# Attention values with their denominators in one product, a deeper pipeline, and keys laid into blocks by DMA

**Profiler page.** How to read it: one execution, slowest core, us unless ns; L and a number is a source line. 1 busy time by engine, 2 the same in 40 slices (tenths; PEclk the granted TensorE clock), 3 DMA queues, 4 the chain that set the end, 5 groups by cost and what they waited for, 6 DMA issues and landing times.

```text
span 1596.1 us, 37412 instructions
## 1 busy us (share of the span) xinstructions
PE 1430.6 (90%) x12154; PEld 1034.8 (65%) x12200; DVE 1367.2 (86%) x2651; ACT 1156.3 (72%) x2168; POOL 1025.9 (64%) x1210
## 2 busy tenths in 40 slices
PE   4899999999999999999999999999938888899998
PEld 3667776777677677767776777677623443566665
DVE  4888888888888888888888888888858999778887
ACT  5777777777777777777777777777637665677876
POOL 6677777777677767676767676767539884233332
PEclk8999999999999999999999999999979999999999
DMA  4011111111111100111111101110014331154444
GB/s 134 21 34 34 42 39 32 32 42 39 32 32 42 39 32 32 42 39 32 32 42 39 32 32 42 39 32 24 21 60 133 106 107 63 58 158 153 144 146 158
DMA packets 99014, 95.68 MB, mean 60 GB/s; under 512 B 6816, under 2 KB 98720, under 8 KB 98976
## 3 DMA queue, kind: packets, MB, share of 16 engines
q1 hardware_dynamic: 98976, 95.19, 18.8%
HBM read 61.61 MB, written 33.55 MB: 60 GB/s over the span
## 4 chain that ended last, share of the span: by engine, by line
PE 52%; ACT 17%; DVE 15%; issue 14%; POOL 1%; DMA 1%; ACTq 0%; SPq 0%; DVEq 0%; POOLq 0%
PE psum L869 9%; ACT kT_hi L530 9%; PE psum L792 8%; PE psum L750 8%; PE psum L898 6%; PE psum L778 6%; ACT q_ops L538 5%; PE psum L779 5%; DVE acc_max L1120 4%; DVE kT_lo L962 3%; DVE m_neg L989 3%; PE psum L668 3%; PE psum L670 3%; PE psum L669 3%; DVE v_pair L971 2%
## 5 line engine op out<-in xcount | busy, mean ns | idle before, releaser
L551 ACT ACTIVATE probs<-psum 120x512 f32<-120x512 f32 x512 | 297.4, 594 | 191.3 <-PE psum L779 169.0
L396 POOL TENSOR_TENSOR kh_hi<-kT_hi,half_mask 128x480 fp32r<-128x480 f32 x256 | 245.0, 988 | 188.2 <-ACT kT_hi L530 188.2
L989 DVE TENSOR_REDUCE m_neg<-psum 128x4 f32<-128x480 f32 x512 | 321.7, 649 | 13.7 <-PE psum L750 3.1
L750 PE MATMUL psum<-kh_hi,q_ops 128*128 128x480 f32 x512 | 223.0, 436 | 85.8 <-DVE v_pair L971 76.4
L869 PE MATMUL psum<-xqT,w1q 128*128 (+1 forms) x978 | 249.0, 383 | 26.7 <-DVE acc_max L1120 18.3
L778 PE MATMUL psum<-q_ops,kh_hi 128*120 128x256 f32 x1024 | 270.8, 290 | 1.6 <-DVE x_max L1018 1.4
L779 PE MATMUL psum<-q_ops,kh_lo 128*120 128x256 f32 x1024 | 261.8, 281 | 0.0
L404 POOL TENSOR_TENSOR kh_lo<-kT_lo,half_mask 64x480 fp32r<-64x480 f32 x256 | 246.3, 980 | 0.0
L1003 DVE RECIPROCAL r_den<-psum 128x256 f32<-128x256 f32 x128 | 224.1, 1751 | 1.0 <-PE psum L792 1.0
L750 PEld LDWEIGHTS psum<-kh_hi,q_ops 128*128 128x128 f32 x512 | 96.9, 189 | 189.4 <-POOL kh_hi L396 92.3
L656 ACT ACTIVATE h_i<-psum,hid_bias,hid_scale 128x512 int16<-128x512 f32 x256 | 178.2, 778 | 55.6 <-PE psum L869 45.8
(11 more groups left out here) (161 smaller groups left out, 3275.5 us busy)
## 6 DMA issues: line engine op xcount, KB each, us to landing
x_t<-x_dram SPq DMA_DIRECT2D x64, 512.0 KB, 4.2
x_t<-in_x SPq DMA_DIRECT2D x64, 256.0 KB, 2.7
x_dram<-xres SPq DMA_DIRECT2D x64, 256.0 KB, 2.1
out<-y_t SPq DMA_DIRECT2D x32, 512.0 KB, 3.2
ctx_t<-in_ctx SPq DMA_DIRECT2D x64, 120.0 KB, 2.5
w_raw<-in_L_ffn_w SPq DMA_DIRECT2D x2, 1024.0 KB, 10.4
w_raw<-in_L_xattn_Wk SPq DMA_DIRECT2D x1, 256.0 KB, 3.8
w_raw<-in_L_xattn_Wv SPq DMA_DIRECT2D x1, 256.0 KB, 4.2
```

The source lines that it names most:

```text
L396: last = pool.tensor_tensor(kh_hi[:, par, c, h], kT_hi[:, c, h].bitcast(F32).unsqueeze(1).to_broadcast([P, HH, KEYS]), half_mask[:].unsque ...
L551: act.activation(probs[0:KEYS, c, hl:hl + 2], bank[B_ST[p % 2]][0:KEYS].rearrange("k (e s) -> k e s", e=2), ACT.Exp, scale=SCALE).then_inc ...
L750: pe.matmul(bank[B_S[u % 2]][:, 0:HH * KEYS], q_ops[:, par, c, h, 0, t * P:(t + 1) * P], kh_hi[:, par, c, h].rearrange("p h k -> p (h k)") ...
L989: dve.tensor_reduce(m_neg[:, par, t, h:h + 4], bank[B_S[u % 2]][:, 0:HH * KEYS].rearrange("p (h k) -> p h k", h=HH), AX.X, ALU.max, negate ...
```

**Timings so far.**

| what | value |
|---|---|
| time, median of 3 runs | 1599.49 us (1599.26 to 1599.88) |
| the profiled execution, its own time | 1597.81 us |
| its span | 1596.1 us |
| PE busy over the span | 1430.6 us (90%) |
| DVE busy | 1367.2 us (86%) |
| ACT busy | 1156.3 us (72%) |
| POOL busy | 1025.9 us (64%) |
| mean granted clock of PE | 0.985 of full speed |

**Task.**

```python
q, k, v = split(layernorm(x) @ Wq + bq), split(ctx @ Wk + bk), split(ctx @ Wv + bv)   # 16 heads of 16
P = softmax(q k^T / 4)                        # over 120 keys
x = x + tanh(g_xattn) * ((P v) @ Wo + bo)
x = x + tanh(g_ffn) * ffn(layernorm(x))       # two linear layers with relu, 256 -> 1024 -> 256,
                                              # inputs rounded to 0..255 by one maximum of the whole tensor,
                                              # weights to int8 per row
```

**Modification.**

- `values` makes one product per head against `v_one`, in which each value column is followed by a column of ones: even rows of the result hold values, odd rows the denominator. Even and odd heads of a chunk lie side by side. ACT copies the result to SBUF (`heads_kept`). Five DMAs a batch then gather the denominators into 64x64, save their reciprocals in DRAM (after a reciprocal of DVE), move the odd heads' values into the odd rows, and spread the reciprocals over the rows (two); POOL multiplies.
- Queries and values of batch i+1 are projected in step i, and inputs of i+2 are transposed in it; the output is still that of i-3. The pipeline has two steps more at the start and two more at the end.
- Keys are projected for two batches at once, and DMA sets their high and low parts into the blocks, which POOL did with a mask. `q_pair` (queries) are written by ACT and DVE as before.
- The context comes to the kernel transposed, Wk, bk and Wo with permuted rows or columns; PE's context transposes are gone.

```diff
+    r_dram = nc.dram_tensor("r_dram", [2, 4, 2, CH * SEQ], F32).ap()
...
+        v_one = sa("v_one", [P, RING, HEADS, DK, 2])
...
+        od = sa("od", [P, 2, 2, CH, SEQ])
+        den_c = sa("den_c", [HALF, 2, HALF])
+        rden_c = sa("rden_c", [HALF, 2, HALF])
+        r_rows = sa("r_rows", [P, 2, CH, SEQ])
+        o_f = sa("o_f", [P, CH, SEQ])
...
-        (B_XT, B_CT), B_S, B_ST, B_O = (0, 1), (2, 3), (4, 5), (6, 7)
-        B_Q, B_KV, B_OP, B_MT = 2, 3, 4, 1
-        MT_AT = CH * KEYS
+        B_XT, B_K, B_Q, B_V, B_MT = 0, 0, 1, 6, 7
+        B_S, B_ST, B_O, B_OP = (2, 3), (4, 5), (6, 7), 4
...
-            for i in range(RING):
-                step(i, i, 0)
-            with eng.Fori(1, BATCH // RING - 1) as j:
+            for i in range(-2, 2 * RING):
+                step(i, i % RING, i // RING)
+            with eng.Fori(2, BATCH // RING - 1) as j:
                 for k in range(RING):
                     step(j * RING + k, k, j)
-            for i in range(BATCH - RING, BATCH + 3):
+            for i in range(BATCH - RING, BATCH + 5):
                 step(i, i % RING, i // RING)
 
...
+            def keys_high_spread(pair, par, b):
+                if isinstance(pair, int):
+                    sp.wait_ge(k_hi, pair + 1)
+                if later(b, 3):
+                    sp.wait_ge(st_done_p, b * PAIRS - 2 * PAIRS)
+                for j in range(HH):
+                    for g in range(2):
+                        sp.dma_start(kh_hi[g * HALF + DK * j:g * HALF + DK * (j + 1), par, :, j].bitcast(F32).rearrange("x h b c k -> x h (b c k)"),
+                                     k_hi_n[ROWS * j:ROWS * (j + 1)].bitcast(F32).rearrange("r b c k -> r (b c k)")).then_inc(kh_hi_landed[par], 16)
+
+            def keys_low_spread(b, pair, slot_k, which, par):
+                if isinstance(pair, int):
+                    sp.wait_ge(k_lo, pair + 1)
+                if later(b, 2):
+                    sp.wait_ge(st_done_p, b * PAIRS - PAIRS)
+                for j in range(HH):
+                    sp.dma_start(kh_lo[DK * j:DK * (j + 1), par, :, j].bitcast(F32).rearrange("x h c k -> x h (c k)"),
+                                 k_lo_n[ROWS * j:ROWS * (j + 1), slot_k, which].bitcast(F32).rearrange("r c k -> r (c k)")).then_inc(kh_lo_landed[par], 16)
+
+            def denominators(b, par):
+                sp.wait_ge(od_first, b + 1)
+                sp.wait_ge(od_second, b + 1)
+                sp.dma_start(den_c[:, par, :],
+                             od[1:P:ROWS, par].rearrange("j g c (q t) -> j (g c q) t", t=HALF)).then_inc(den_landed[par], 16)
+
+            def reciprocals_saved(b, par):
+                sp.wait_ge(rden_b, b + 1)
+                sp.dma_start(r_dram[par].rearrange("j g (q t) -> (j g q) t", t=HALF), rden_c[:, par, :]).then_inc(r_saved[par], 16)
+
+            def odd_heads_moved(par, nth):
+                sp.wait_ge(den_landed[par], 16 * nth + 16)
+                sp.dma_start(od[1:P:2, par, 0], od[0:P:2, par, 1]).then_inc(o_moved[par], 16)
+
+            def reciprocals_spread(b, par, nth):
+                sp.wait_ge(r_saved[par], 16 * nth + 16)
+                for g in range(2):
+                    sp.dma_start(r_rows[g:P:2, par].rearrange("p c s -> p (c s)"),
+                                 r_dram[par, :, g].unsqueeze(1).to_broadcast([4, DK, CH * SEQ])).then_inc(r_landed[par], 16)
+
+            def step(i, r, turn):
+                par, other = r % 2, 1 - r % 2
+                if exists(i, -3):
+                    reciprocals_saved(i - 3, other)
+                    odd_heads_moved(other, halved(r, turn, -3))
+                if exists(i, 0):
+                    keys_low_spread(i, halved(r, turn, 0), r // 2, par, par)
+                if exists(i, -3):
+                    reciprocals_spread(i - 3, other, halved(r, turn, -3))
+                if exists(i, 1) and r % 2 == 1:
+                    keys_high_spread(halved(r, turn, 1), ((r + 1) // 2) % 2, i + 1)
+                if exists(i, -1) and exists(i, 3):
+                    sp.wait_ge(xres_ready, i)
+                    load_x(i + 3, slot(r, 3))
+                if r % 2 == 0 and exists(i, 4):
+                    sp.wait_ge(ct_lo, halved(r, turn, 2) + 1)
+                    load_ctx(i + 4)
+                if exists(i, -4):
+                    store(i - 4, r)
+                if exists(i, -2):
+                    denominators(i - 2, par)
...
+            def context_low(pair, par):
+                pool.wait_ge(ct_hi, pair + 1)
+                pool.tensor_tensor(ctxT_lo[:, par], ctx_t[:], ctxT_hi[:, par].bitcast(F32), ALU.subtract).then_inc(ct_lo, 1)
+
+            def normalised_output(b, par, nth):
+                pool.wait_ge(o_moved[par], 16 * nth + 16)
+                pool.wait_ge(r_landed[par], 32 * nth + 32)
+                if later(b, 1):
+                    pool.wait_ge(o_lo_b, b)
+                pool.tensor_tensor(o_f[:], od[:, par, 0], r_rows[:, par], ALU.mult).then_inc(norm_done, 1)
+
+            def o_low(b):
+                pool.wait_ge(o_hi_b, b + 1)
+                pool.tensor_tensor(o_lo[:], o_f[:], o_hi[:].bitcast(F32), ALU.subtract).then_inc(o_lo_b, 1)
+
+            context_low(0, 0)
 
             def step(i, r, turn):
+                par, other = r % 2, 1 - r % 2
+                if exists(i, -1):
+                    residual_base(i - 1, slot(r, -1), turned(r, turn, -1))
+                if exists(i, 2):
+                    rstd(i + 2, par)
+                    first_normalised(i + 2, par, slot(r, 2))
                 if exists(i, -3):
+                    normalised_output(i - 3, other, halved(r, turn, -3))
+                if r % 2 == 1 and exists(i, 3):
+                    context_low(halved(r, turn, 3), ((r + 3) // 2) % 2)
+                if exists(i, -3):
+                    o_low(i - 3)
 
             batches(pool, step)
...
+            def context_high(pair, par):
+                act.wait_ge(ctx_loaded, 16 * pair + 16)
+                if later(pair, 2):
+                    act.wait_ge(v_done, pair * 2 - 2)
+                act.activation(ctxT_hi[:, par], ctx_t[:], ACT.Copy).then_inc(ct_hi, 1)
...
+            def keys_high(pair, before, nth):
+                act.wait_ge(k_done, pair + 1)
+                if later(pair, 1):
+                    act.wait_ge(kh_hi_landed[before], 128 * nth + 128)
+                for c in range(CH):
+                    last = act.activation(k_hi_n[:, :, c], bank[B_K][:, c * 2 * KEYS:(c + 1) * 2 * KEYS].rearrange("p (b k) -> p b k", b=2),
+                                          ACT.Identity, bias=bk_c[:, c:c + 1])
+                last.then_inc(k_hi, 1)
...
+            def heads_kept(b, par, c, done):
+                act.wait_ge(pv_done_h, b * 2 + (c + 1))
+                if later(b, 2):
+                    act.wait_ge(norm_done, b - 1)
+                act.activation(od[:, par, :, c], bank[B_O[c]].rearrange("p (g s) -> p g s", g=2), ACT.Copy).then_inc(done, 1)
...
+                if exists(i, 1):
+                    queries_high(i + 1, slot(r, 1))
                 for p in range(PAIRS):
                     if exists(i, -1):
                         exp_pair(i - 1, p)
+                    if p == 1 and exists(i, -2):
+                        heads_kept(i - 2, par, 1, od_second)
+                    if p == 3 and exists(i, 2):
+                        second_normalised(i + 2, par, slot(r, 2))
+                    if p == 3 and exists(i, 2) and r % 2 == 0:
+                        keys_high(halved(r, turn, 2), r // 2, turn)
+                    if p == 3 and exists(i, 0):
+                        for h in range(2):
+                            queries_high_again(i, r, par, h)
+                    if p == 5 and exists(i, -3):
+                        o_high(i - 3)
+                    if p == 5 and exists(i, 2):
+                        inputs_high(i + 2)
+                    if p == 6 and exists(i, -1):
+                        heads_kept(i - 1, other, 0, od_first)
+                if r % 2 == 1 and exists(i, 3):
+                    context_high(halved(r, turn, 3), ((r + 3) // 2) % 2)
...
+            def keys(pair, par, b):
+                if isinstance(b, int) and b == 0:
+                    pe.wait_ge(wlo, 3)
+                pe.wait_ge(ct_lo, pair + 1)
+                if later(b, 1):
+                    pe.wait_ge(xt_lo, b)
+                for m in range(CH):
+                    for c in range(CH):
+                        last = split_product(bank[B_K][:, m * 2 * KEYS:(m + 1) * 2 * KEYS].rearrange("p (b k) -> p b k", b=2),
+                                             weight(1, c, m * P, (m + 1) * P),
+                                             (ctxT_hi[:, par, :, c], ctxT_lo[:, par, :, c]), c == 0, c == CH - 1)
+                last.then_inc(k_done, 1)
...
-            def values(b, slot, c, what):
-
-                if what == 0:
-                    pe.wait_ge(exp_done_p, b * PAIRS + (4 * c + 4))
```

(152 more changed lines are left out.)

476 lines of the change are left out of this document (163 added, 313 removed).

**Outcome.** Slower: a run takes 3.8% more time than it did.

The changed kernel takes 1659.07 us (median of 4 runs, 1657.5 to 1660.36), the kernel before 1599.38 us on the same chip: a ratio of 1.0376, 95% interval 1.0361 to 1.0390. It is slower by 60 us. The profiled execution has a span of 1655.7 us, and TensorE's mean granted clock fell from 0.985 to 0.902.

A forecast was written before the change was run, and what follows sets the result against it. PE was taken to bound the attention stage: 13.3 us of work plus 2 to 2.5 of waits, about 15.4 us a batch instead of 17.8, saving 155 us less about 10 at the ends; predicted 1,445 us, range 1,380 to 1,500.

The forecast's parts named there:

- TensorE's work per batch: Attention stage: product against ones (2.1 us), context transposes and half the key matmuls (1.0 us) leave PE, so it needs about 13.3 us.
- The other engines: Attention stage, per batch: DVE falls to about 11 us, ACT ends near 12.5 us, POOL and the DMA engines have room.
- The context's copy and subtraction ahead of the output's low half: Odd steps: ACT's copy follows the last exponent, POOL's subtraction and the low half follow; 4 us of idle PE.
- Key and query halves on VectorE between two maxima: Even steps: the keys' and queries' low halves lie on DVE between two maxima, worth perhaps 1.5 us.
- DMA waits in the reciprocals' way: SP's queue, some 16 issues a batch of 0.4 us with waits between: reciprocals or keys might come too late, 3 us a batch.
- the case against: SP's queue delivers reciprocals or keys too late, 3 us more a batch: period 18.4 us, time 1,645 us; chance of slower 0.05.
- All idle time: Attention stage: odd-step and even-step waits together make some 2 to 2.5 us a batch, so the period becomes about 15.4 us.
- The ends of the stage: Four more steps at the ends of the attention stage, most of them chains of DMA waits, give back about 10 us.
- the forecast's own sum: Whole kernel: 2.4 us saved times 64, 155 us, less about 10 us given back at the ends; predicted 1,445 us.
- the step before: Attention stage of the kernel before: about 1,140 us for 64 batches, taken as 17.8 us a batch.

**Why the prediction was wrong.**

The forecast was 1,445 us, faster, and the kernel took 1,659 us, slower.

The main cause of the outcome is that TensorE stands idle for 6.6 to 7.2 us ahead of every second output product, because the low half of that product's input comes late, and that it works at half clock behind each such gap. Two waits make the gap: a trip of the softmax denominators' reciprocals through DRAM, and the context's subtraction, which GpSimd takes ahead of the output's low half. With both removed (the rows of reciprocals filled once with a constant, so that the normalisation is left out, and the context's subtraction moved behind the output's low half) the kernel took 1384.23 us, 275 us less. With three orders changed and the whole computation kept (the context's subtraction behind the output's low half, the reciprocals ahead of VectorE's wait for the previous output product, the spreading ahead of the keys' low parts in SyncE's queue) it took 1416.76 us, 242 us less than the change and 11% less than before.

Point by point:

- TensorE's work per batch would fall from 16.5 to 13.3 us: right. In the kernel with both waits removed, at a granted clock of 1.00, it is busy for 13.3 us a batch.
- The other engines would stay below it: right. In the same kernel VectorE is busy for 11.1 us a batch (about 11 forecast) and ScalarE for 11.8 (12.5 forecast, though the terms given for it, 13.5 less 2.8 plus 1.2, make 11.9).
- The context's copy and subtraction ahead of the output's low half, 4 us of idle TensorE in every odd step: right in place and size. With the reciprocals' trip taken out and nothing else, the gap was 4.25 us in each odd step. Moving that one subtraction alone gave 113 us.
- Key and query halves on VectorE between two maxima, perhaps 1.5 us in every even step: too much. The changed kernel's waits for them are 0.7 us ahead of the input transposes and 0.2 us ahead of a score product (9.3 and 3.2 us from 100 to 600 us, 14 times each).
- DMA waits in the reciprocals' way, none in the likeliest case and 3 us a batch only in the case against it: this is the step that failed. I counted SyncE's issues but didn't lay the trip into the step. VectorE makes the reciprocals of a batch only when the output product of the batch before is done; save, five other issues, spreading and landing take 10.1 us, and multiplication and two halves 3.6 more until the output product can start (from 608.80 to 622.5 us in the trace); the product itself takes 1.5 us at full clock and 2.9 at half. That is a loop from output product to output product of 15.2 to 16.6 us, as long as the whole step that I forecast, even where nothing else is late. In even steps it ends just under TensorE's work; in odd ones it comes on top of the context's wait and lengthens the gap from 4.25 to 6.6 us and more. It also holds ScalarE, whose later exponents and context copy stand behind its use of the result, so that the two waits add up. All idle time came to 110 / 500 x 18.46 = 4.1 us a batch where I had 2 to 2.5. The case against, 18.4 us a step and 1,645 us, came close to what was measured, but in part by luck: it had 5.1 us of idle time a batch at full clock, and measured were 4.1 us and the half clock.
- The clock: left out altogether. I priced idle time at its own length. In this kernel the gaps were followed by stretches at half clock (0.50 for at least 5.5 us behind one of 6.8 us), in which matmuls started 0.21 us apart and not 0.12. That is 14.4 us of busy time for 13.3 us of work, 1.1 us a batch. The Trainium skill (TensorE: Matmul & The Clock Gate, part 1, The HAM clock gate) says that the array runs at 1.2 GHz by default and that activity releases the throttle to 2.4 GHz; this case's traces agree, with 1.00 ahead of the gap, 0.50 behind it, and 1.00 from 100 to 600 us in the kernels whose gaps are 0.7 us.
- The ends of the stage, 10 us for the added steps: about right, as far as a remainder shows it. Span less 64 steps is 1596.1 - 64 x 17.71 = 463 us before and 1655.7 - 64 x 18.46 = 474 us after; that DMA waits make it is not shown.

The sum of the terms: a step of 13.3 + 2.1 = 15.4 us was forecast, and 14.4 + 4.1 = 18.5 us was measured (18.46 from product to product). The 3.1 us, 64 times, are 196 of the 214 us missed; the forecast's own sum, 1,600 less 155 plus 10, was 1,455 and not 1,445 us, which is another 10. Most of the rest is the step before, taken as 17.8 us where the trace has 17.71.

What the runs don't settle: how the cost of the change splits between its two waits. The effects depend on each other. With the trip alone taken out the kernel gained 104 us, with the context moved alone 113 us, and with both 275 us, more than the sum of 217. The clock is one reason: with one of the two waits removed it was 0.90 and 0.94, and with both 1.00.

**What to carry to other kernels.**

Where a result leaves the engines by DMA and comes back in the same step of a hand-made pipeline, write down the whole trip, issue by issue, from what starts it to what needs it, and look for the wait that ties its start to the end of the previous one: such a loop is a lower bound for the step, whatever the engines have to do. In a queue in fixed order, put what the critical result needs ahead of what is needed a step later; here three changes of order, with no work removed, were worth 242 us of 1,659. And price a gap on TensorE with the half clock behind it, not by its length alone: gaps in every second step held the mean clock of the changed kernel at 0.89, though it came back to 1.00 between them.

**What the runs showed of the hardware.**

- DMAs on the same queue landed after very different times. The save of 16 KB to DRAM landed in 1.7 us; the two spreadings, 128 KB each and read from DRAM by many partitions, had landed 4.9 us behind the start of the issue of the second. Whether eight key DMAs stood behind them made no difference: from 300 to 800 us the multiplication began 6.1 us behind the first one's issue with them and 6.2 us without, in the mean. With the spreading ahead of the four key DMAs it was 5.3 us. The Trainium skill (DMA: Bandwidth & Descriptors, Anatomy of one DMA) puts the fixed part of a DMA issued by GpSimd at about 2.0 us, mostly the receipt of the last byte. These are issued by SyncE; the small save, at 1.7 us, is near that, and the spreadings take more.
- The issue of one DMA took SyncE 0.4 to 0.65 us, dearer for those of the keys' rows (about 0.6 us) than for a load of 256 KB (0.42 us):

```profile
630.78 5.08 SPq L316 DMA_DIRECT2D kh_hi<-k_hi_n  x8
636.07 0.42 SPq L282 DMA_DIRECT2D x_t<-in_x  x1
```

Eight small ones are 5.1 us of queue, over a quarter of a step. (Timeline of SP in the changed kernel.)
- A gap of 0.7 us in every second step left the granted clock at 1.00 from 100 to 600 us; gaps of 2.5 us and more in every second step left it at 0.88 to 0.94. A gap's length alone doesn't tell what follows. In the kernel with the reciprocals first and the context behind, a gap of 2.65 us lay in a stretch of full clock from 604.5 to 662.4 us, while with the next gap, of 2.58 us, came 6.9 us at 0.51 (662.4 to 669.3 us).
